# Attention's software pipeline one step shorter: shift and exp four steps after the scores, the product with the values five

## The chip, the core and the metric

One core of a Trainium2 chip runs the whole kernel in one launch. The metric is the device time of that launch in microseconds (us). Engines are named as in the profile: PE is TensorE (matmul), PEld its weight loads, DVE is VectorE, ACT ScalarE, POOL GpSimd, SP SyncE. Each engine works off its own queue of instructions in order and waits on semaphores that other engines raise.

## The reference

Four layers follow each other, each on the normalised sum of all before: a linear-attention time mix over 2,048 tokens of width 256, a feed-forward layer with eight low-rank experts, softmax attention, and a feed-forward layer with eight routed experts. The change is in the third. Cut to what matters, it computes

```
x = _layernorm(x)                      # 2048 tokens, 256 wide
q, k, v = x @ Wq + bq, x @ Wk + bk, x @ Wv + bv       # 16 heads of 128
scores = einsum("bqhd,bkhd->bhqk", q, k) / sqrt(128)
attn = softmax(scores, axis=-1)
out = einsum("bhqk,bkhd->bqhd", attn, v)
x = x + out @ Wo + bo
```

All of it is in float32 with no mask. The weights come as codes and scales that are multiplied on the chip.

## The kernel before, in words

Attention works in 64 units (`U`), each one head with 512 queries (`BT`); four units (`NB`) make a head. A unit has four steps (`CH`), and each step takes 512 keys, four tiles of 128 (`KPC`). One loop over `STEPS` (64 x 4, and 9 more for the tail) stands in the program of each engine, and step `s` issues work of several units at once. In step `s`, unit `u` and block `c` are `divmod(s, 4)`:

- **Scores** of block (u, c) are formed on PE (`score`, L1489). Operands are split into a high and a low part, and `three` (L820) multiplies high by high, high by low and low by high: 12 matmuls of 512 columns in a step, into four PSUM banks. ACT copies them out in two halves (`keep`, L1594), DVE keeps the running maximum of each half (`largest`, L1661), and PE may overwrite a bank only when that is done (semaphore `maxed`).
- **The maximum.** When a unit's four blocks are through, DVE folds the two maxima (`fold_top`, L1673). In the next step (c = 0 of the next unit) PE transposes the result (`turn_top`, L1502), DVE reduces it to one value for each query (`row_max`, L1677), and PE spreads that over all partitions into `psum_m` (`spread_top`, L1510).
- **Shift and exp.** `SUB` steps after the scores, DVE subtracts the maximum from the block in two halves (`shift`, L1654), ACT takes the exponential in place (`exp`, L1603), and ACT copies the first tile of the block, rounded, as its high part (`split_hi`, L1608). POOL sums the exponentials (`add_up`, L1785) and between the two halves makes the low part of the first tile (`split_lo`, L1776).
- **The product with the values.** `PV` steps after the scores PE multiplies the block by the values (`weigh`, L1518): three tiles in plain float32, each in two passes over 512 columns, and the first tile by `three` with the high and low parts. All four blocks add up in the one bank `psum_o`, which the next unit may enter only after ACT and DVE have taken the output's two parts (`out_hi`, L1616, and `out_lo`, L1693).
- **Output.** PE transposes the sums (`sum_rows`, L1538), DVE inverts them (`invert_sums`, L1685), PE multiplies the output by its weights in two halves (`project_out`, L1546), and DVE adds them to `x_tok` (`add`, L1698).

Beside this, PE projects the queries of the next unit in every c = 1 step, the keys of the next head in the four steps of each fourth unit, and the values of the next two heads in eight jobs over seven steps of each eight units (`values`, L1238). These projections, `turn_top`, `sum_rows` and `project_out` take turns in the two halves of `psum_w`; the list `jobs` fixes their order, and each waits (`claim`) until DVE has emptied the half that the last job but one used. The scores of 512 queries against 2,048 keys lie in two buffers, `prob[u % 2]`.

Before the change `SUB` is 5 and `PV` is 6: the shift of a unit's first block comes in step c = 1 of the next unit, one step after the spreading of its maximum, and the product of this block in step c = 2.

Of the kernel before, what the change touches and what calls it, by code (L numbers as in the profile page):

```python
# [1210 lines left out]
def attention(nc, w, x_tok, ident, ln):  # L1211
# [14 lines left out]
    CH = 4  # L1226
    KPC = KT // CH
    U = NH * NB
    SUB, PV = 5, 6
    STEPS = U * CH + 9  # L1230

    PAIRED = (1, 1, 1, 1)
# [19 lines left out]
    for s in range(STEPS):  # L1252
        u, c = divmod(s, CH)
# [18 lines left out]
    with ExitStack() as ctx:  # L1272
# [116 lines left out]
        with ExitStack() as inner:  # L1389
# [51 lines left out]
            with nc.Block() as block:  # L1441
# [20 lines left out]
                def _(pe):  # L1462
# [52 lines left out]
                            last = nc.tensor.transpose(psum_m[:, bass.ts(t, P)], row_top[:, t:t + 1].to_broadcast([P, P]), ident[:])  # L1515
                        last.then_inc(top_spread, 1)

                    def weigh(u, c):  # L1518
                        if u % (2 * NB) == 0:
                            pe.wait_ge(w_free, jobs["v", u // (2 * NB), 2 * c + 1] + 1)  # L1520
                        if c == 0 and u >= 1:
                            pe.wait_ge(oT_lo_ready, u)
                        half = bass.ts(u // NB % 2, HD)
                        for t in range(PAIRED[c], KPC):
                            pe.wait_ge(exp_done, 2 * (u * CH + c) + t // 2 + 1)
                            kt = c * KPC + t
                            nc.tensor.matmul(psum_o[:], v[:, plain_at[kt], half], prob[u % 2][:, kt, :],  # L1527
                                             start=(c == 0 and t == PAIRED[c]), stop=False)
                        pe.wait_ge(p_lo_ready, u * CH + c + 1)
                        slot = (u * CH + c) % 2  # L1530
                        for t in range(PAIRED[c]):
                            kt = c * KPC + t
                            last = three(nc, psum_o[:], v_hi[:, split_at[kt], half], v_lo[:, split_at[kt], half],
                                         p_hi[:, slot, t, :], p_lo[:, slot, t, :],
                                         start=False, stop=(c == CH - 1 and t == PAIRED[c] - 1))
                        last.then_inc(pv_done, 1)
# [22 lines left out]
                    for s in range(STEPS):  # L1559
                        u, c = divmod(s, CH)  # L1560
                        pu, pc = divmod(s - PV, CH)
                        if u < U:
                            score(u, c)
                        if c == 0 and 1 <= u <= U:
                            turn_top(u - 1)
                        if c == 1 and u + 1 < U:
                            project(0, *divmod(u + 1, NB))
                        if s < 3:
                            project(1, 0, s + 1)
                        if u % NB == NB - 1 and u < U - 1:  # L1570
                            project(1, u // NB + 1, c)
                        if c == 2 and 2 <= u < U + 2:
                            sum_rows(u - 2)
                        if 0 <= pu < U:
                            weigh(pu, pc)
                        if c == 0 and 1 <= u <= U:
                            spread_top(u - 1)
                        if c == 3 and 2 <= u < U + 2:
                            project_out(u - 2, 0)
                        if c == 0 and 3 <= u < U + 3:  # L1580
                            project_out(u - 3, 1)
                        g, pairs = values(s)
                        for n in pairs:
                            project_v(g, n)

                @block.scalar
                def _(act):
                    def project_hi(m, h, b):
                        key = ("qk"[m], h, b)
                        act.wait_ge(w_ready, jobs[key] + 1)  # L1590
                        nc.scalar.activation((q_hi, k_hi)[m][:, bass.ts(b % 2 if m == 0 else b, BT)], bank(key), ACT.Identity,
                                             bias=cols[:, m, h:h + 1]).then_inc(hi_ready, 1)

                    def keep(u, c, half):  # L1594
                        n = 2 * (u * CH + c) + half
                        if u >= 2 and half == 0:
                            act.wait_ge(pv_done, (u - 2) * CH + c + 1)
                            act.wait_ge(summed, ((u - 2) * CH + c + 1) * 2)
                        act.wait_ge(scored, n + 1)
                        nc.scalar.activation(pair(u, c, half), psum_s[:, 2 * half:2 * half + 2, :],  # L1600
                                             ACT.Copy).then_inc(kept, 1)

                    def exp(u, c, half):  # L1603
                        act.wait_ge(shifted, 2 * (u * CH + c) + half + 1)
                        part = pair(u, c, half)
                        nc.scalar.activation(part, part, ACT.Exp, scale=SCALE).then_inc(exp_done, 1)  # L1606

                    def split_hi(u, c):  # L1608
                        n = u * CH + c
                        act.wait_ge(exp_done, 2 * n + 1)  # L1610
                        if n >= 2:
                            act.wait_ge(pv_done, n - 1)
                        nc.scalar.activation(p_hi[:, n % 2, 0:PAIRED[c]], prob[u % 2][:, c * KPC:c * KPC + PAIRED[c], :],  # L1613
                                             ACT.Copy).then_inc(p_hi_ready, 1)

                    def out_hi(u):  # L1616
                        act.wait_ge(pv_done, (u + 1) * CH)
                        if u >= 1:
                            act.wait_ge(w_ready, jobs["out", u - 1, 1] + 1)
                        nc.scalar.activation(oT_hi[:], psum_o[:], ACT.Copy).then_inc(oT_hi_ready, 1)  # L1620

                    project_hi(0, 0, 0)
                    project_hi(1, 0, 0)
                    for s in range(STEPS):
                        u, c = divmod(s, CH)
                        eu, ec = divmod(s - SUB, CH)
                        if c == 2 and 2 <= u < U + 2:
                            out_hi(u - 2)
                        for half in range(2):
                            if u < U:  # L1630
                                keep(u, c, half)
                            if 0 <= eu < U:
                                exp(eu, ec, half)
                                if half == 0:
                                    split_hi(eu, ec)
                        if c == 1 and u + 1 < U:
                            project_hi(0, *divmod(u + 1, NB))
                        if s < 3:
                            project_hi(1, 0, s + 1)
                        if u % NB == NB - 1 and u < U - 1:  # L1640
                            project_hi(1, u // NB + 1, c)

                @block.vector
                def _(dve):
# [96 lines left out]
                    for s in range(STEPS):  # L1741
                        u, c = divmod(s, CH)
                        eu, ec = divmod(s - SUB, CH)
                        if 0 <= eu < U:
                            shift(eu, ec, 0)
                        if c == 2 and 2 <= u < U + 2:
                            out_lo(u - 2)
                        if 0 <= eu < U:
                            shift(eu, ec, 1)
                        if u < U:  # L1750
                            largest(u, c, 0)
                        if c == 0 and 1 <= u <= U:
                            row_max(u - 1)
                        if u < U:
                            largest(u, c, 1)
                            if c == CH - 1:
                                fold_top(u)
                        if c == 1 and u + 1 < U:
                            project_lo(0, *divmod(u + 1, NB))
                        if s < 3:  # L1760
                            project_lo(1, 0, s + 1)
                        if u % NB == NB - 1 and u < U - 1:
                            project_lo(1, u // NB + 1, c)
                        if c == 2 and 2 <= u < U + 2:
                            invert_sums(u - 2)
                        if c == 3 and 2 <= u < U + 2:
                            add(u - 2, 0)
                        if c == 0 and 3 <= u < U + 3:
                            add(u - 3, 1)
                        g, pairs = values(s)  # L1770
                        for n in pairs:
                            take_v(g, n)
# [652 lines left out]
```

## Time and profile before

| | us |
|---|---|
| median of 3 runs | 2815.0 |
| lowest, highest | 2806.64, 2819.25 |
| profiled execution | 2814.02 |
| its span, first to last instruction | 2812.1 |
| PE busy | 2670.7 (95%) |
| PEld busy | 1828.5 (65%) |
| DVE busy | 2052.3 (73%) |
| POOL busy | 1852.0 (66%) |
| ACT busy | 1470.5 (52%) |

The attention layer lies between about 505 and 2542 us of the span; the scores of its pipelined loop start near 533. Matmuls are pipelined and their ends are modelled: a record of a matmul reaches past the start of the next, so pitches are read from starts. A plain float32 product of 512 columns is shown as two passes, and a timeline merges alike instructions that follow each other (x6 are three tiles of two passes).

### The profile page before, as it was taken

To read this page: it belongs to the slowest core of one execution; us is meant where nothing else is said; L and a number is where in the kernel's file an instruction comes from. 1 tells how busy PE (TensorE), PEld (TensorE's weight loads), DVE (VectorE), ACT (ScalarE), POOL (GpSimd) and SP (SyncE) were. 2 spreads that over 40 slices of the span, in tenths; PEclk is the share of its full clock that TensorE was granted. 3 is DMA by queue.
4 is the path that set the end of the run, shared out by engine and by line. 5 is a ranking of instruction groups with operands and counts; after the bars stand their busy time and mean duration, and the time that the engine had idled before them with its cause. 6 is when DMAs were issued, how large, how long until landed. Compare 5 with 4: busy or idle time off the path is not lost. (4 is left out here: it accounts for less than half of the span.)

```text
span 2812.1 us, 32141 instructions
## 1 busy us (share of the span) xinstructions
PE 2670.7 (95%) x10762; PEld 1828.5 (65%) x10763; DVE 2052.3 (73%) x2575; ACT 1470.5 (52%) x1818; POOL 1852.0 (66%) x1131
## 2 busy tenths in 40 slices
PE   7886999799999999999999999999999999996898
PEld 2333676566777677767767766776777777654665
DVE  6776443588888888888888888888888888875111
ACT  2323222266656665665666566666656656662122
POOL 2542400368878977887797788779878877895133
PEclk9997899899999999999999999999999999997999
DMA  2001000100000000000000000000000000005421
GB/s 67 0 0 53 0 0 0 38 14 5 16 0 14 16 5 14 4 16 1 14 16 4 10 8 16 1 14 12 8 10 8 8 1 5 1 1 154 163 58 49
DMA packets 58305, 57.84 MB, mean 21 GB/s; under 512 B 8910, under 2 KB 53201, under 8 KB 58162
## 3 DMA queue, kind: packets, MB, share of 16 engines
q1 hardware_dynamic: 55186, 48.79, 6.3%
q0 software_dynamic: 2976, 7.22, 0.9%
q8 instruction: 80, 1.31, 0.2%
q14 instruction: 63, 0.52, 0.1%
HBM read 46.65 MB, written 10.24 MB: 20 GB/s over the span
## 5 line engine op out<-in xcount | busy, mean ns | idle before, releaser
L1600 ACT ACTIVATE at_prob<-at_psum_s 128x1024 f32<-128x1024 f32 x512 | 521.6, 1019 | 609.4 <-PE at_psum_s L824 542.2
L1527 PE MATMUL at_psum_o<-at_prob,at_v 128*128 128x512 f32 x1536 | 703.1, 594 | 1.6 <-issue 1.6
L1671 DVE TENSOR_TENSOR at_top<-at_psum_s,at_top 128x1024 f32<-128x1024 f32 x448 | 547.2, 1221 | 190.8 <-ACT at_prob L1600 187.3
L1658 DVE TENSOR_TENSOR at_prob<-at_prob,at_psum_m 128x1024 f32<-128x1024 f32 x512 | 603.2, 1209 | 0.1
L1796 POOL TENSOR_TENSOR at_acc<-at_acc,at_prob 128x1024 f32<-128x1024 f32 x192 | 455.8, 2374 | 186.7 <-ACT at_prob L1606 182.3
L1606 ACT ACTIVATE at_prob<-at_prob 128x1024 f32<-128x1024 f32 x512 | 538.1, 1051 | 52.9 <-DVE at_prob L1658 52.9
L1800 POOL TENSOR_TENSOR at_acc<-at_acc,at_prob 128x1024 f32<-128x1024 f32 x192 | 487.4, 2539 | 0.0
L1527 PEld LDWEIGHTS at_psum_o<-at_prob,at_v 128*128 128x128 f32 x1536 | 282.4, 190 | 260.9 <-issue 241.3
L822 PE MATMUL at_psum_s<-at_q_hi,at_k_hi 128*128 128x512 f32 x1024 | 400.6, 391 | 5.0 <-DVE at_k_lo L1650 5.0
L823 PE MATMUL at_psum_s<-at_q_lo,at_k_hi 128*128 128x512 f32 x1024 | 400.7, 391 | 0.0
L824 PE MATMUL at_psum_s<-at_q_hi,at_k_lo 128*128 128x512 f32 x1024 | 399.5, 390 | 0.0
L1782 POOL TENSOR_TENSOR at_p_lo<-at_prob,at_p_hi 128x512 fp32r<-128x512 f32 x256 | 334.8, 1308 | 0.0
L1791 POOL TENSOR_TENSOR at_acc<-at_prob 128x1024 f32<-128x1024 f32 x64 | 153.3, 2395 | 182.0 <-ACT at_prob L1606 149.5
L822 PEld LDWEIGHTS at_psum_s<-at_q_hi,at_k_hi 128*128 128x128 f32 x1024 | 192.4, 188 | 43.7 <-DVE at_k_lo L1650 6.4
L824 PEld LDWEIGHTS at_psum_s<-at_q_hi,at_k_lo 128*128 128x128 f32 x1024 | 192.3, 188 | 41.7
L823 PEld LDWEIGHTS at_psum_s<-at_q_lo,at_k_hi 128*128 128x128 f32 x1024 | 192.3, 188 | 35.6
L822 PE MATMUL at_psum_o<-at_p_hi,at_v_hi 128*128 128x512 f32 x256 | 203.2, 794 | 2.7 <-POOL at_p_lo L1782 2.7
L1613 ACT ACTIVATE at_p_hi<-at_prob 128x512 fp32r<-128x512 f32 x256 | 162.0, 633 | 9.3 <-PE at_psum_o L824 1.3
L1707 DVE SCALAR_TENSOR_TENSOR x_tok<-at_psum_w,at_rsum,x_tok 128x256 f32<-128x256 f32 x256 | 111.3, 475 | 63.5 <-PE at_psum_w L824 63.5
L1331 POOL TENSOR_TENSOR at_w_hi<-at_codes,at_scales 128x256 fp32r<-128x256 f32 x32 | 23.8, 743 | 198.2 <-DMA at_scales<-in_at_wq_scales 188.1
L1178 ACT ACTIVATE lf_hidden<-lf_psum_h,lf_b 128x512 f32<-128x512 f32 x64 | 41.1, 686 | 146.4 <-PE lf_psum_h L824 146.4
L822 PE MATMUL at_psum_w<-at_x_hi,at_w_hi 128*128 128x512 f32 x256 | 103.5, 404 | 3.8 <-PEq L65 3.8
(338 smaller groups left out, 4517.2 us busy)
## 6 DMA issues: line engine op xcount, KB each, us to landing
ef_gate_up<-in_ef_gate_up SPq DMA_DIRECT2D x8, 1024.0 KB
ef_down<-in_ef_down SPq DMA_DIRECT2D x8, 512.0 KB
ef_rows_in<-ef_zeros SPq DMA_DIRECT2D x23, 128.5 KB, 5.2
ef_rows<-ef_rows_in SPq DMA_DIRECT2D x23, 128.5 KB, 2.3
x_tok<-in_L_attn_x SPq DMA_DIRECT2D x4, 512.0 KB, 6.9
lf_w<-in_L_ffn_W SPq DMA_DIRECT2D x2, 1024.0 KB, 6.5
at_codes<-in_at_wq_codes SPq DMA_DIRECT2D x16, 128.0 KB, 2.2
at_scales<-in_at_wq_scales SPq DMA_DIRECT2D x64, 32.0 KB, 3.1
```

What stands on the lines that cost most here:

```text
L822: nc.tensor.matmul(out, a_hi, b_hi, start=start, stop=False, **kw)
L823: nc.tensor.matmul(out, a_hi, b_lo, start=False, stop=False, **kw)
L824: return nc.tensor.matmul(out, a_lo, b_hi, start=False, stop=stop, **kw)
L1527: nc.tensor.matmul(psum_o[:], v[:, plain_at[kt], half], prob[u % 2][:, kt, :], start=(c == 0 and t == PAIRED[c]), stop=False)
L1600: nc.scalar.activation(pair(u, c, half), psum_s[:, 2 * half:2 * half + 2, :], ACT.Copy).then_inc(kept, 1)
L1606: nc.scalar.activation(part, part, ACT.Exp, scale=SCALE).then_inc(exp_done, 1)
L1613: nc.scalar.activation(p_hi[:, n % 2, 0:PAIRED[c]], prob[u % 2][:, c * KPC:c * KPC + PAIRED[c], :], ACT.Copy).then_inc(p_hi_ready, 1)
L1658: nc.vector.tensor_tensor(part, part, psum_m[:].unsqueeze(1).to_broadcast([P, 2, BT]), ALU.subtract).then_inc(shifted, 1)
L1671: nc.vector.tensor_tensor(top2[:], part, top2[:], ALU.max).then_inc(maxed, 1)
L1782: nc.gpsimd.tensor_tensor(p_lo[:, n % 2, 0:PAIRED[c]], part, p_hi[:, n % 2, 0:PAIRED[c]].bitcast(F32), ALU.subtract).then_inc(p_lo_ready, 1)
L1796: nc.gpsimd.tensor_tensor(acc2[:], acc2[:], pair(u, c, 0), ALU.add).then_inc(summed, 1)
L1800: nc.gpsimd.tensor_tensor(acc2[:], acc2[:], pair(u, c, 1), ALU.add).then_inc(summed, 1)
```

## The change

`SUB` goes from 5 to 4 and `PV` from 6 to 5, so everything after the scores comes one step earlier. The shift of a unit's first block now falls into the very step (c = 0 of the next unit) in which its maximum is turned and spread. DVE issues these two shifts at the end of that step, behind the maxima, and ACT both exponentials behind both copies. On PE the spreading moves into `weigh`, between its second and third plain tile, and `weigh` comes after `project_out` except in the c = 3 steps, where it comes before it, as it did in all. `out_hi` and `out_lo` move from step c = 2 to c = 1. The value jobs follow `PV` and move one step too, all but the first eight, which keep their steps 2 to 5. `sum_rows`, `invert_sums`, `project_out`, `add` and POOL's splits of weights keep their steps.

```diff
--- before.py
+++ after.py
@@ -1226,7 +1226,7 @@
     CH = 4
     KPC = KT // CH
     U = NH * NB
-    SUB, PV = 5, 6
+    SUB, PV = 4, 5
     STEPS = U * CH + 9
 
     PAIRED = (1, 1, 1, 1)
@@ -1515,7 +1515,7 @@
                             last = nc.tensor.transpose(psum_m[:, bass.ts(t, P)], row_top[:, t:t + 1].to_broadcast([P, P]), ident[:])
                         last.then_inc(top_spread, 1)
 
-                    def weigh(u, c):
+                    def weigh(u, c, between=None):
                         if u % (2 * NB) == 0:
                             pe.wait_ge(w_free, jobs["v", u // (2 * NB), 2 * c + 1] + 1)
                         if c == 0 and u >= 1:
@@ -1524,6 +1524,8 @@
                         for t in range(PAIRED[c], KPC):
                             pe.wait_ge(exp_done, 2 * (u * CH + c) + t // 2 + 1)
                             kt = c * KPC + t
+                            if between is not None and t == PAIRED[c] + 2:
+                                spread_top(between)
                             nc.tensor.matmul(psum_o[:], v[:, plain_at[kt], half], prob[u % 2][:, kt, :],
                                              start=(c == 0 and t == PAIRED[c]), stop=False)
                         pe.wait_ge(p_lo_ready, u * CH + c + 1)
@@ -1571,15 +1573,18 @@
                             project(1, u // NB + 1, c)
                         if c == 2 and 2 <= u < U + 2:
                             sum_rows(u - 2)
-                        if 0 <= pu < U:
+                        spreads = u - 1 if c == 0 and 1 <= u <= U else None
+                        if c == 3 and 0 <= pu < U:
                             weigh(pu, pc)
-                        if c == 0 and 1 <= u <= U:
-                            spread_top(u - 1)
                         if c == 3 and 2 <= u < U + 2:
                             project_out(u - 2, 0)
                         if c == 0 and 3 <= u < U + 3:
                             project_out(u - 3, 1)
                         g, pairs = values(s)
+                        if c != 3 and 0 <= pu < U:
+                            weigh(pu, pc, spreads)
+                        elif spreads is not None:
+                            spread_top(spreads)
                         for n in pairs:
                             project_v(g, n)
 
@@ -1624,12 +1629,19 @@
                     for s in range(STEPS):
                         u, c = divmod(s, CH)
                         eu, ec = divmod(s - SUB, CH)
-                        if c == 2 and 2 <= u < U + 2:
+                        if c == 1 and 2 <= u < U + 2:
                             out_hi(u - 2)
                         for half in range(2):
                             if u < U:
                                 keep(u, c, half)
+                            if c == 0:
+                                continue
                             if 0 <= eu < U:
+                                exp(eu, ec, half)
+                                if half == 0:
+                                    split_hi(eu, ec)
+                        if c == 0 and 0 <= eu < U:
+                            for half in range(2):
                                 exp(eu, ec, half)
                                 if half == 0:
                                     split_hi(eu, ec)
@@ -1741,11 +1753,11 @@
                     for s in range(STEPS):
                         u, c = divmod(s, CH)
                         eu, ec = divmod(s - SUB, CH)
-                        if 0 <= eu < U:
+                        if 0 <= eu < U and ec > 0:
                             shift(eu, ec, 0)
-                        if c == 2 and 2 <= u < U + 2:
+                        if c == 1 and 2 <= u < U + 2:
                             out_lo(u - 2)
-                        if 0 <= eu < U:
+                        if 0 <= eu < U and ec > 0:
                             shift(eu, ec, 1)
                         if u < U:
                             largest(u, c, 0)
@@ -1755,6 +1767,9 @@
                             largest(u, c, 1)
                             if c == CH - 1:
                                 fold_top(u)
+                        if 0 <= eu < U and ec == 0:
+                            shift(eu, 0, 0)
+                            shift(eu, 0, 1)
                         if c == 1 and u + 1 < U:
                             project_lo(0, *divmod(u + 1, NB))
                         if s < 3:
```

## Rows read from the trace of the kernel before

**Rows 1.** Busy us (instructions) by stretch and engine; clock, DMA share, GB/s.

```profile
600.00:850.00 250.00, 249.73 (x1065) 177.54 (x1064) 211.15 (x238) 159.54 (x187) 204.15 (x118) 1.00 0.03 8
...
2498.00:2542.00 44.00, 33.80 (x117) 19.59 (x115) 24.25 (x33) 18.04 (x23) 36.98 (x20) 0.88 0.00 1
```

**Rows 2.** Groups by line, 600 to 2500 us: busy us, mean ns, idle us.

```profile
L1527 PE MATMUL at_psum_o<-at_prob,at_v 128*128 128x512 f32 x1481 | 676.3, 592 | 1.6 <-issue 1.6
```

**Rows 3.** Timeline of PE, a plain unit: start, length, instruction.

```profile
1673.83 0.40 PE L822 MATMUL at_psum_s<-at_q_hi,at_k_hi 128*128 128x512 f32 x1
...
1680.32 0.60 PE L1515 MATMUL at_psum_m<-ident,at_row_top 128*128 128x128 f32 x4
...
1681.45 0.40 PE L822 MATMUL at_psum_s<-at_q_hi,at_k_hi 128*128 128x512 f32 x1
...
1685.58 2.74 PE L1527 MATMUL at_psum_o<-at_prob,at_v 128*128 128x512 f32 x6
...
1688.86 0.39 PE L822 MATMUL at_psum_s<-at_q_hi,at_k_hi 128*128 128x512 f32 x1
...
1692.04 2.74 PE L1527 MATMUL at_psum_o<-at_prob,at_v 128*128 128x512 f32 x6
...
1695.31 0.39 PE L822 MATMUL at_psum_s<-at_q_hi,at_k_hi 128*128 128x512 f32 x1
...
1698.03 2.73 PE L1527 MATMUL at_psum_o<-at_prob,at_v 128*128 128x512 f32 x6
...
1702.00 0.40 PE L822 MATMUL at_psum_s<-at_q_hi,at_k_hi 128*128 128x512 f32 x1
```

**Rows 4.** Timelines of PE and DVE at the loop's start, step 5.

```profile
571.19 0.28 PE L822 MATMUL at_psum_w<-at_wv_hi,at_x_hi 128*128 128x256 f32 x1
...
572.45 0.28 PE L824 MATMUL at_psum_w<-at_wv_hi,at_x_lo 128*128 128x256 f32 x1
...
575.17 0.75 DVE L1650 SCALAR_TENSOR_TENSOR at_q_lo<-at_psum_w,at_cols,at_q_hi 128x512 fp32r<-128x512 f32 x1 [0.30 <-ACT at_q_hi L1591]
...
575.98 0.58 PE L822 MATMUL at_psum_w<-at_wv_hi,at_x_hi 128*128 128x256 f32 x1 [3.25 <-DVE at_q_lo L1650]
...
578.71 0.62 PE L822 MATMUL at_psum_s<-at_q_hi,at_k_hi 128*128 128x512 f32 x1
```

**Rows 5.** Timelines of PE, ACT, DVE and POOL in the tail.

```profile
2503.39 0.63 PE L1507 MATMUL at_psum_w<-ident,at_top 128*128 128x128 f32 x4 [1.16 <-DVE at_top L1675]
...
2505.19 1.06 ACT L1606 ACTIVATE at_prob<-at_prob 128x1024 f32<-128x1024 f32 x1 [3.67 <-DVE at_prob L1658]
...
2506.21 0.68 DVE L1682 TENSOR_REDUCE at_row_top<-at_psum_w 128x4 f32<-128x512 f32 x1
...
2506.81 1.05 ACT L1606 ACTIVATE at_prob<-at_prob 128x1024 f32<-128x1024 f32 x1
...
2513.80 2.37 POOL L1791 TENSOR_TENSOR at_acc<-at_prob 128x1024 f32<-128x1024 f32 x1 [0.17 <-POOL at_acc L1805]
...
2535.48 1.26 POOL L1805 TENSOR_TENSOR at_acc<-at_acc 128x512 f32<-128x512 f32 x1
```

**Rows 6.** Timelines of ACT, DVE and POOL in that plain unit.

```profile
1675.50 1.03 ACT L1600 ACTIVATE at_prob<-at_psum_s 128x1024 f32<-128x1024 f32 x1 [2.21 <-PE at_psum_s L824]
...
1678.16 1.22 DVE L1668 COPY at_top<-at_psum_s 128x1024 f32<-128x1024 f32 x1
...
1679.89 1.21 DVE L1671 TENSOR_TENSOR at_top<-at_psum_s,at_top 128x1024 f32<-128x1024 f32 x1
...
1682.45 2.34 DVE L1658 TENSOR_TENSOR at_prob<-at_prob,at_psum_m 128x1024 f32<-128x1024 f32 x2
...
1686.56 1.05 ACT L1606 ACTIVATE at_prob<-at_prob 128x1024 f32<-128x1024 f32 x1
...
1687.74 2.40 POOL L1791 TENSOR_TENSOR at_acc<-at_prob 128x1024 f32<-128x1024 f32 x1 [0.86 <-ACT at_prob L1606]
...
1690.10 1.30 POOL L1782 TENSOR_TENSOR at_p_lo<-at_prob,at_p_hi 128x512 fp32r<-128x512 f32 x1
```

## The prediction

> **What bounds the kernel now.** I read the busy time by stage first. In the attention stage TensorE (PE) is recorded busy for 249.73 us of a stretch of 250 us, at a granted clock of 1.00; VectorE (DVE) for 211, GpSimd (POOL) for 204, ScalarE (ACT) for 160 [rows 1]. The end of a matmul is modelled, so a busy PE could still hide gaps. The list by line answers this in part: the 1,481 passes of the product with the values show 1.6 us of idle time before them over 1,900 us [rows 2]. The rest comes from the starts in the timeline of one plain unit (a head with 512 queries, in which no keys or values are projected for later): its four steps begin 7.62, 7.41, 6.45 and 6.69 us apart [rows 3]. A step is made of fixed parts: scores 2.72 (1695.31 to 1698.03), the product with the values 3.27 (1692.04 to 1695.31), the output product 0.70 (the step of 6.69 less these two), four transposes about 0.45 (the step of 6.45 less the same two). Such parts add up to the whole step. PE is not late anywhere in it, so the order in which results reach PE costs nothing there.
>
> PE does wait at two ends. At the start it idles 3.25 us before 575.98, until the low half of the queries is made, and the value job behind that gap takes 2.73 us where the one from 571.19 took 1.4 [rows 4]. At the end, from 2498 to 2542 us, PE is busy for 33.80 of 44 us, POOL for 36.98 [rows 1]: there POOL's sums are the bound and run on from the first add of the last unit at 2513.80 to 2536.74 [rows 5].
>
> **The change, part by part.** No instruction is added or removed: the same scores, shifts, exponentials, sums and products in another order. No DMA moves; SP's waits are on weight splits, which keep their steps. So the price of each edit is lateness only. Durations come from the profiled execution: 2,814.02 us, of which 2,812.1 is the span. The median of the runs is 2,815.0, 1.0 above it.
>
> *Start.* The first product with the values comes one step earlier, behind the query projection that ends at 571.19, in the place of the gap. Its six passes take 2.56 us (3.27 less three products of about 0.23), the last three products wait for POOL until about 573.9, and it ends near 574.7. Two value jobs of 1.4 follow, the second no longer held by the queries, whose low half starts at 575.17 as before. The next scores start near 577.5 instead of 578.71 [rows 4]: 1.2 us gained, with one product done in advance.
>
> *End.* After the last scores the last unit's maxima are turned at 2503.39, as before, since their fold is not moved. On DVE the row maximum now stands ahead of the shifts; before, it started only at 2506.21, behind two of them. On PE follow the transposes (0.43), the output product (to 2504.5), four passes of 0.427 (to 2506.2) and the spreading (a record of 0.60: 2506.8). First shift to 2508.0, first exponential from 2508.1, the second 1.62 later and done at 2510.8, POOL's first add at 2510.95 instead of 2513.80. POOL is free by then, as one block less lies behind it. The rest of the tail is POOL's 22.9 us in both [rows 5]. Gain 2.85 us.
>
> *Steady part, small holds.* The 1.6 us of idle time [rows 2] fall on units that also make values. Whether they go is open, since a value job now stands behind an output product whose bank DVE frees only after the shifts. I take no change, bounds -2 and +4.
>
> *Steady part, the new chain.* The chain from maximum to exponential now has to run inside the step that begins a unit and half of the next. I count from the start S of this step. What lay ahead of the spreading ends 6.49 after S; the product (3.27) now comes after it and the output product (0.70) before, so the weighing starts at 3.92, four passes end at 5.63, and the spreading is recorded done at 6.23 [rows 3]. DVE is free by then: ACT's copy of the scores starts 1.67 after S and takes 1.03, and DVE's copy, row maximum and second maximum, 2.94 together (1678.16 to 1681.10), end at 5.64. Two shifts (2.34) run from 6.27 to 8.61, exponentials from 7.5 to 10.2 (the pitch of [rows 5]). POOL's first add starts 0.13 later (1687.61 to 1687.74), the low part of the probabilities 2.36 after that and lasts 1.30: ready at 13.97 [rows 6]. PE wants it in the next step, 4.13 after its start (1681.45 to 1685.58) plus six passes: 7.62 + 4.13 + 2.56 = 14.31. The margin is 0.34 us; loading the weights for it needs a part. A second reckoning agrees: the margin before is 3.2 us (1691.40 to 1694.60), the exponential comes 3.6 us earlier, the need 6.46, which leaves 0.3.
>
> The cover is just enough. Behind the waiting product on PE stand the next scores, and ACT, DVE and POOL wait for those. The wait would recur in 41 of 63 units: in 15 PE projects keys in the first step, in 7 it has two value jobs there, and these push the need back by 1.4 us or more. Each 0.1 us costs 4 us. Bounds for a unit: 0 (PE has no gap there that could go, so a gain is excluded) and 0.4 (the chain late by twice the margin). I take 0.1, near the row that gives a margin about zero: +4 us. Other margins of this kind (the last unit's output must leave the accumulator before the weighing; POOL splits weights ahead of some remainders) get 5 us at the upper end only.
>
> Sum: 2,814.0 - 1.2 - 2.85 + 4 = 2,814 us, no change (within 0.5%, 14 us, about what a measurement of this kernel tells from none). Ends: -4 - 2 gives 2,808, and -4 + 16.4 + 4 + 5 gives 2,835.
>
> **A rule weighed.** Weight loads are busy for 177.54 of 250 us, 71%, matmuls for 249.73 [rows 1]. The Trainium skill ("Perfetto Trace Analysis", Identifying the Most-Contended Engine) says that matmul busy time is a poor measure of the distance to the limit, and the share of weight loads a good one; by it PE has 29% in hand, and a shorter pipeline could gain. The starts of [rows 3] speak against it here: parts of fixed length fill the step, and loads are short beside passes of 0.43 us.
>
> **Rivals.**
> - *Late remainder* (slower). The low part of a unit's first block on POOL is later than reckoned, and PE waits for it in each unit's second step. With a wait of 0.6 us, 41 units cost 25 us, less the ends' 4: 2,835. It counts as slower from 0.44 us on (18 us less 4). For it: a margin near zero at the end of nine operations on four engines, one of them (the spreading) in the middle of a product on PE. Against it: lengths that repeat to a few hundredths, and parts counted at full record length.
> - *DVE late for the scores* (slower). In the second step ACT copies scores only after both exponentials and the output's high half, about 10.7 after S instead of 9.3; its second copy then ends near 14.2 and DVE's second maximum near 15.4, while the scores' second half wants the bank at 16.4. Margin 1 us; were it 1.5 us late, 0.5 x 63 less 4: 2,842.
> - *PE not at its limit* (faster). If the busy PE hides waits for results that come earlier now, the steps shorten: 1% of 1,900 us is 19 us, with the ends 2,791. Against it the starts of [rows 3].
> - *Ends hidden anyway.* Start and tail give nothing, as another engine ends last: 2,818, inside the forecast's band.
>
> **How the numbers follow.** Forecast with the hidden ends 0.80, late remainder 0.13, DVE late 0.03, PE not at its limit 0.04. So faster 0.04, same 0.80, slower 0.16. The range goes from 2,804 (the lower end less 4, as single runs spread from 2,806.64 to 2,819.25) to 2,834, the upper end, and leaves out the longer part of the late remainder.
>
> **What would show it.** Right: plain steps still begin 7.6, 7.4, 6.45 and 6.7 us apart, the low part of the first block ends just before its product in the second step, the gap before 575.98 is filled, and POOL's first add of the last unit comes about 13 us after the last scores instead of 15.7. Wrong: a recurring wait of PE for POOL's remainder in second steps (late remainder), waits of the scores for DVE (DVE late), or steps below 7.4 and 6.45 us (PE not at its limit).

## The result, and the profile after

The changed kernel takes 2931.5 us (median of 4 runs, 2914.71 to 2945.32) against 2816.3 of before: ratio 1.0414, 95% interval 1.0348 to 1.0479. It is 4% slower, where no change (2,814 us) was forecast and the range ended at 2,834. The profiled execution took 2917.81 us with a span of 2915.9.

The windows of attention come first: the 250 us of [rows 1], and the tail (busy us and instructions of PE, PEld, DVE, ACT, POOL; granted clock, DMA share, GB/s).

```profile
600.00:850.00 250.00, 239.67 (x993) 169.07 (x992) 210.51 (x223) 151.11 (x177) 192.37 (x111) 0.98 0.03 7
2608.00:2652.00 44.00, 34.62 (x123) 20.86 (x122) 24.40 (x32) 18.13 (x22) 37.16 (x20) 0.93 0.00 1
```

PE lost 10 us of 250 in the steady part and issued 72 matmuls fewer; the tail is no busier or idler than before. What PE waits for is in the list by line (whole span: busy us, mean ns, idle us before and what ended it), with the product of [rows 2] for comparison (600 to 2600 us).

```profile
L1687 DVE TENSOR_TENSOR at_top<-at_top 128x512 f32<-128x512 f32 x64 | 164.6, 2572 | 2.2
L1507 PE MATMUL at_psum_w<-ident,at_top 128*128 128x128 f32 x256 | 43.3, 296 | 57.4 <-DVE at_top L1687 57.4
```

```profile
L1529 PE MATMUL at_psum_o<-at_prob,at_v 128*128 128x512 f32 x1466 | 684.2, 596 | 0.0
```

The transposes of the maxima (L1507) wait 57 us for `fold_top` (L1687). Before, the same 64 folds took 1,425 ns each and these transposes waited 1.2 us (whole span):

```profile
L1675 DVE TENSOR_TENSOR at_top<-at_top 128x512 f32<-128x512 f32 x64 | 91.2, 1425 | 2.2
L1507 PE MATMUL at_psum_w<-ident,at_top 128*128 128x128 f32 x256 | 38.3, 272 | 1.2 <-DVE at_top L1675 1.2
```

The 2,572 ns are no slower fold but a mixture: 13 of the 64 took 5.71 to 7.82 us, ten of them 7.75 to 7.82.

One of these ten, in the timelines of DVE, POOL and PE (start, length, instruction):

```profile
1672.15 1.23 DVE L1683 TENSOR_TENSOR at_top<-at_psum_s,at_top 128x1024 f32<-128x1024 f32 x1 [1.02 <-ACT at_prob L1605]
1673.41 7.77 DVE L1687 TENSOR_TENSOR at_top<-at_top 128x512 f32<-128x512 f32 x1
```

```profile
1671.65 2.41 POOL L1815 TENSOR_TENSOR at_acc<-at_acc,at_prob 128x1024 f32<-128x1024 f32 x1
1674.01 0.74 POOL L1333 TENSOR_TENSOR at_codes<-at_codes,at_scales 128x256 f32<-128x256 f32 x1
1674.71 2.40 POOL L1811 TENSOR_TENSOR at_acc<-at_acc,at_prob 128x1024 f32<-128x1024 f32 x1
1677.05 1.28 POOL L1797 TENSOR_TENSOR at_p_lo<-at_prob,at_p_hi 128x512 fp32r<-128x512 f32 x1
1678.27 2.35 POOL L1815 TENSOR_TENSOR at_acc<-at_acc,at_prob 128x1024 f32<-128x1024 f32 x1
1680.70 1.60 POOL L1820 TENSOR_TENSOR at_acc<-at_acc 128x512 f32<-128x512 f32 x1
```

```profile
1681.32 1.08 PE L1507 MATMUL at_psum_w<-ident,at_top 128*128 128x128 f32 x4 [4.78 <-DVE at_top L1687]
```

The fold stands still through five POOL instructions whose records meet without a gap. The first gap is 0.08 us long (1680.62 to 1680.70), before the instruction that waits for POOL's own last sum; the fold ends 0.56 us behind it, and PE has idled for 4.78 us. Before, the fold of the same unit was asked for 0.1 us after the start of a low part and got in behind it, while the next sum was long (2.84 us):

```profile
1611.74 1.74 DVE L1675 TENSOR_TENSOR at_top<-at_top 128x512 f32<-128x512 f32 x1
```

```profile
1611.64 1.28 POOL L1782 TENSOR_TENSOR at_p_lo<-at_prob,at_p_hi 128x512 fp32r<-128x512 f32 x1
1612.89 2.84 POOL L1800 TENSOR_TENSOR at_acc<-at_acc,at_prob 128x1024 f32<-128x1024 f32 x1
```

The wait of PE costs more than its own length. The changed kernel's windows around it:

```profile
1676.50:1681.50 5.00, 0.22 (x2) 0.21 (x2) 5.00 (x3) 1.02 (x1) 4.92 (x4) 0.84 0.00 0
1682.00:1686.00 4.00, 4.00 (x14) 3.41 (x14) 2.82 (x3) 0.00 (x0) 0.99 (x2) 0.50 0.16 45
```

In the idle 5 us the granted clock falls (0.84 on average), and for the next 4 us PE is granted 0.50 (1.2 of 2.4 GHz): the products for the keys start 0.43 us apart there (1682.63 and 1683.06) and 0.23 us apart in the next step (1694.40 and 1694.63). The step that holds this wait takes 16.46 us instead of 9.12, so 7.3 us are lost by a wait of 4.78; in the ten units with the longest folds it takes 15.5 to 16.8.

The changed parts themselves went as worked out. A plain unit, PE and POOL, and the loop's start and the tail (they answer to [rows 3 to 6]):

```profile
1716.19 0.40 PE L822 MATMUL at_psum_s<-at_q_hi,at_k_hi 128*128 128x512 f32 x1
...
1723.81 0.40 PE L822 MATMUL at_psum_s<-at_q_hi,at_k_hi 128*128 128x512 f32 x1
...
1730.21 0.70 PE L822 MATMUL at_psum_o<-at_p_hi,at_v_hi 128*128 128x512 f32 x1
...
1731.22 0.39 PE L822 MATMUL at_psum_s<-at_q_hi,at_k_hi 128*128 128x512 f32 x1
...
1737.68 0.39 PE L822 MATMUL at_psum_s<-at_q_hi,at_k_hi 128*128 128x512 f32 x1
```

```profile
1726.51 2.40 POOL L1806 TENSOR_TENSOR at_acc<-at_prob 128x1024 f32<-128x1024 f32 x1 [6.95 <-ACT at_prob L1611]
1728.86 1.30 POOL L1797 TENSOR_TENSOR at_p_lo<-at_prob,at_p_hi 128x512 fp32r<-128x512 f32 x1
```

```profile
576.42 2.74 PE L1529 MATMUL at_psum_o<-at_prob,at_v 128*128 128x512 f32 x6
...
582.43 0.40 PE L822 MATMUL at_psum_s<-at_q_hi,at_k_hi 128*128 128x512 f32 x1
...
2618.34 0.63 PE L1507 MATMUL at_psum_w<-ident,at_top 128*128 128x128 f32 x4 [1.14 <-DVE at_top L1687]
```

```profile
2619.00 0.69 DVE L1694 TENSOR_REDUCE at_row_top<-at_psum_w 128x4 f32<-128x512 f32 x1
```

```profile
2626.25 2.36 POOL L1806 TENSOR_TENSOR at_acc<-at_prob 128x1024 f32<-128x1024 f32 x1 [3.27 <-ACT at_prob L1611]
...
2647.90 1.26 POOL L1820 TENSOR_TENSOR at_acc<-at_acc 128x512 f32<-128x512 f32 x1
```

Plain steps still begin 7.62, 7.41 and 6.46 us apart; the low part is ready at 1730.16, 0.05 before its product starts. The weight load of that product waits for it, 0.35 us in this unit, and recurs in the list of waits (600 to 2600 us: us in all, times, longest):

```profile
PEld at_psum_o L822 <- POOL at_p_lo L1797: 16.9, 53, 0.4
```

No step is longer for it: the six plain passes ahead last until about 1730.51 (1727.95 and 2.56), and the load ends at 1730.40.

To see where the 100 us lie I took, from the starts of the scores on PE, the length of each of the 255 steps, in every profile. "Key units" are the 15 in which keys are projected (four steps each), "value stretches" the 7 of ten steps in which value jobs run; the last column runs from the start of the last scores to the span's end. The kernels are those of the experiments below.

| us | first 6 steps | key units | value stretches | other steps | from last scores |
|---|---|---|---|---|---|
| before | 45.93 | 505.8 | 583.1 | 827.8 | 316.7 |
| before, second profile | 45.95 | 508.1 | 583.0 | 827.9 | 307.3 |
| before, one-operand fold | 46.25 | 505.8 | 582.1 | 829.0 | 306.7 |
| changed | 44.53 | 604.3 | 584.7 | 839.0 | 305.5 |
| changed, one-operand fold | 44.70 | 528.1 | 581.7 | 828.9 | 303.6 |
| the same, keys first | 44.71 | 507.5 | 581.5 | 828.7 | 303.5 |

98.5 us were lost in key units and 11.1 in other steps, most of the latter in two first steps of 12.57 instead of 7.62. In the last column the first profile of before is long in the last layer, which the change does not touch: 275.3 us after POOL's last sum of attention, 264.8 to 266.7 in the other five. One wait of POOL for a DMA there (`ef_before`) took 55.3 us, and 45.4 to 46.7 in the ten other profiles.

### The profile page after: what moved, and what is told of

Its sections match the earlier page's. It is cut to its first block and busy times, and to the rows that moved or that the text cites. A ratio compares the mean times of both kernels' runs of the same rounds, so it can differ in the third digit from the quotient of the medians.

```text
span 2915.9 us, 32141 instructions
## 1 busy us (share of the span) xinstructions
PE 2706.6 (93%) x10762; PEld 1844.6 (63%) x10763; DVE 2138.4 (73%) x2575; ACT 1468.0 (50%) x1818; POOL 1847.6 (63%) x1131
## 5 line engine op out<-in xcount | busy, mean ns | idle before, releaser
L1529 PE MATMUL at_psum_o<-at_prob,at_v 128*128 128x512 f32 x1536 | 717.9, 597 | 4.6 <-DVE at_oT_lo L1707 4.6
L822 PEld LDWEIGHTS at_psum_s<-at_q_hi,at_k_hi 128*128 128x128 f32 x1024 | 192.2, 188 | 45.4 <-DVE at_k_lo L1662 6.4
L1687 DVE TENSOR_TENSOR at_top<-at_top 128x512 f32<-128x512 f32 x64 | 164.6, 2572 | 2.2
L822 PE MATMUL at_psum_w<-at_x_hi,at_w_hi 128*128 128x512 f32 x256 | 110.6, 432 | 20.3 <-DVE at_k_lo L1662 16.3
```

The lines of the kernel that those rows point to most:

```text
L822: nc.tensor.matmul(out, a_hi, b_hi, start=start, stop=False, **kw)
L1687: nc.vector.tensor_tensor(top[:], top2[:, 0], top2[:, 1], ALU.max).then_inc(top_ready, 1)
```

## The experiments

**The fold with one SBUF operand.** The theory: the fold is a maximum with both operands in SBUF, and POOL's sums keep it out of SBUF. The Trainium skill ("SBUF — State Buffer", SBUF: two separate sides, and Who interferes with whom) states such a rule: a VectorE instruction with two SBUF inputs shares a read interface with GpSimd, the one that starts first holds it for its whole length, and a reduction never contends on trn2.

```diff
-nc.vector.tensor_tensor(top[:], top2[:, 0], top2[:, 1], ALU.max)...
+nc.vector.tensor_reduce(top[:], top2[:].rearrange("p j n -> p n j"), AX.X, ALU.max)...
```

> Theory (the fold is shut out): in the changed kernel the fold of the maxima, a VectorE maximum with both operands in SBUF, cannot start while GpSimd runs its sums back to back; 13 folds take 5.7 to 7.8 us instead of 1.4. This kernel is the changed one with the fold written as a tensor_reduce over the same two halves, one SBUF operand. If the two operands are what shuts it out, the folds take about 1.2 us each, none over 2, the waits of the transposes of the maxima (56 + 61 us) go, and the time falls by about 90 us, to 2,840 (2,825 to 2,855). Rival (the shortened chain itself, or a GpSimd that is late with its low part, keeps PE waiting; the long folds are a symptom of late scores): the form of the fold makes no difference, 2,915 to 2,945. Rival (VectorE has too little time in the last step of a unit, whatever it reads): the fold stays long, 2,915 to 2,945.

Measured: 2826.0 us (ratio to before 1.0045, interval 1.0031 to 1.0059), 105 below the changed kernel. All 64 folds now cost the same, and the transposes no longer wait:

```profile
L1687 DVE TENSOR_REDUCE at_top<-at_top 128x512 f32<-128x1024 f32 x64 | 80.8, 1263 | 2.2
L1507 PE MATMUL at_psum_w<-ident,at_top 128*128 128x128 f32 x256 | 38.3, 272 | 1.0 <-DVE at_top L1687 1.0
```

By steps the fold cost 76.2 in key units, 3.0 in value stretches and 10.0 elsewhere, 89 us in the profiled execution; 56 of them are the waits of the transposes (13 times, 600 to 2600 us). The forecast of 2,840 was too high by 14. It took about 90 us, read from one execution of 2917.8, off the median of 2931.5, and the changed kernel's runs spread over 31 us, which would be some four long folds at 7.3 us a step (an estimate).

**A pause of GpSimd.** Here the fold is left as it was; POOL waits for it at the place of the 7.8-us folds (`at` counts the 16 steps of a head, and 11 is the last step of its third unit, ahead of the key unit).

```diff
 eu, ec = divmod(s - SUB, CH)
+if at == 11 and s < U * CH:
+    pool.wait_ge(top_ready, s // CH + 1)
 if 0 <= eu < U:
     add_up(eu, ec)
```

> The changed kernel, its fold left as it is (two SBUF operands); one wait added: in the last step of every fourth unit, where the 7.8-us folds were, GpSimd begins its next block of sums only once the fold is done. Theory (the fold needs a pause of GpSimd, nothing else): these folds take about 1.2 to 2.2 us, the first steps of the units that project keys fall from 15.5-16.7 to 9.1 us, 71 to 76 us are saved in all; the one or two 5.7-us folds of other units may stay, as may the keys' 20 us: 2,850 (2,835 to 2,865). Rival (GpSimd is late, or the chain is too short, and PE waits for its low part): holding GpSimd up makes it worse, above 2,931.

Measured: 2853.9 us (1.0157, 1.0127 to 1.0188), as the theory said: holding POOL up made the kernel 78 us faster. The first of the ten longest folds, now:

```profile
738.58 1.94 DVE L1687 TENSOR_TENSOR at_top<-at_top 128x512 f32<-128x512 f32 x1
```

```profile
736.85 2.42 POOL L1815 TENSOR_TENSOR at_acc<-at_acc,at_prob 128x1024 f32<-128x1024 f32 x1
739.20 0.76 POOL L1333 TENSOR_TENSOR at_codes<-at_codes,at_scales 128x256 f32<-128x256 f32 x1
740.59 2.40 POOL L1811 TENSOR_TENSOR at_acc<-at_acc,at_prob 128x1024 f32<-128x1024 f32 x1 [0.63 <-DVE at_top L1687]
```

It still misses the boundary at 739.2 and runs in POOL's pause. All 16 folds at this place take 1.95 us or less, and the 15 first steps of key units 9.12 to 9.14. Two folds of 8.05 and 8.08 stand in units without the pause.

**The keys first.** The second steps of key units take 10.12 us instead of 8.77. In the list of waits (us in all, times, longest) of the changed kernel, 600 to 2600 us:

```profile
DVE at_k_lo L1662 <- ACT at_k_hi L1596: 37.2, 30, 2.2
PE at_psum_w L822 <- DVE at_k_lo L1662: 16.3, 15, 1.1
```

```diff
 # ScalarE, and VectorE likewise with project_lo and the shifts
+if c == 0 and u % NB == NB - 1 and u < U - 1:
+    project_hi(1, u // NB + 1, c)
 if c == 0 and 0 <= eu < U:
     ...two exponentials
-if u % NB == NB - 1 and u < U - 1:
+if c > 0 and u % NB == NB - 1 and u < U - 1:
     project_hi(1, u // NB + 1, c)
```

> The changed kernel, with one order changed in the 15 units that project keys: in their first step ScalarE makes the high half of the keys ahead of the two exponentials, and VectorE the low half ahead of the two shifts. Theory (the second step of these units, 10.12 us instead of 8.77, waits for the bank of the keys, which the low half frees only after the moved exponentials): these steps return to about 8.8 us, 15 x 1.35 = 20 us less, 2,911 (2,895 to 2,930, since the long folds still scatter). Rival (the step is longer because GpSimd's low part is late there): no change, 2,931, and the steps stay at 10.1 us.

Measured alone: 2880.4 us (1.0220, 1.0176 to 1.0265), below the expected range. The steps are back at 8.76 to 8.80 as the theory said. The other 30 us of the 51 are not accounted for: in the profiled executions, which lie 25 us apart, 13 folds took over 5 us before this edit and 14 with it, and of the other executions there is no trace. On the kernel whose folds don't scatter:

> The changed kernel with the fold as a reduction and the keys' halves ahead of the exponentials and shifts, without the earlier addition. Theory (the keys' order is worth 15 x 1.35 = 20 us by itself, the addition in value units nothing: there the two steps of 11.04 + 8.79 only became 10.44 + 9.56): 2,807 (2,803 to 2,811), as with the addition moved. Rival (the addition is worth the 4 us that its first step suggests, 7 x 0.6): 2,811 or more.

Measured: 2805.4 us (0.9962, 0.9950 to 0.9974). Key units fall from 528.1 to 507.5, by 20.5 us, as expected. With the third edit, the output's addition ahead of the shifts in 7 steps:

> The changed kernel with the fold as a reduction, the keys' halves ahead of the exponentials and shifts, and, in the 7 units that make values in their first step, the addition of the output ahead of the shifts. Theory (three separate losses, about 90, 20 and 7 us, and a gain of 1.4 + 2.5 us at the two ends): all three go, the steady part is as long as before the change, and the ends' gain is left: 2,812 (2,803 to 2,822), no difference from before that can be told. Rival (the shorter pipeline itself costs PE time in plain units, hidden now behind the long folds): 2,830 or more. Rival (with the holds gone PE had time in hand): below 2,800.

Measured: 2807.4 us (0.9970, 0.9959 to 0.9981). The two other losses are away; the addition is worth nothing (value stretches 582.9 with it, 581.5 without). A loss of 7 us in value units, which I had read from one step (11.45 instead of 10.47), does not exist: value jobs moved by a step, and the ten steps together changed by 1.6 in the seven stretches, of which the long folds alone make 3.0.

**Before, with the same fold.**

> The kernel before the change, with the fold as a reduction. Theory (before the change every fold found a gap in GpSimd's work, at most 1.76 us): nothing to gain, the same within 5 us of before. Rival (the form of the fold is worth something by itself, for instance because the folds of before also kept PE waiting): faster by over 14 us, in which case the gain of the first kernel says nothing about the change.

Measured: 2807.6 us (0.9972, 0.9959 to 0.9986), 6.6 below before and a little more than the 5 expected. Its steps are those of before. So I profiled before again:

> The kernel before, unchanged, for a second profile: the fold as a reduction made it 6.6 us faster, though no fold of its profile was long. If folds of before are shut out in some executions (one costs 5 to 8 us), a fold over 5 us may show in this profile, and attention is longer than 1,963 us from its first score to its last; if the difference lies in the last layer (275 us after the end of attention in the profile of before, 265 in those of the other kernels), attention is 1,963 us long and the last layer between 265 and 275 us.

Measured: 2811.8 us in the one run, and one fold is long, though not over 5 us; attention is 1,965.0 us long. The fold was asked for at the start of a low part and let in only behind this, a sum and a weight split:

```profile
2231.59 4.75 DVE L1675 TENSOR_TENSOR at_top<-at_top 128x512 f32<-128x512 f32 x1
```

Its step took 11.29 instead of 9.01. Before had the hazard too: one fold of 128 in two profiles. Both once more, side by side on one chip:

> The kernel before with the fold as a reduction, a second time, beside the next one on one chip. Theory (executions of the kernel before now and then have a fold shut out, as in its second profile): again about 6 us faster than before, ratio 0.997 to 0.999. Rival (chance of the first comparison): the ratio's interval holds 1.

> The changed kernel with the fold as a reduction and the keys' halves first, a second time. Theory (with both losses away the change is worth what its ends give: 1.5 us at the start and 3.2 us from the last scores on, less 0.8 us in the steady part, by the two profiles): 4 us below the kernel before with the same fold. Rival (the steady part loses more than the profiles show): not below it.

Measured: 2807.1 us (0.9976, 0.9964 to 0.9987) and 2805.2 us (0.9967, 0.9953 to 0.9980). The gain of the fold in the kernel before is real; one long fold, 2.3 us in its step, doesn't fill 6.6, so part of it is unexplained. The mended change is 1.9 us below, by intervals that overlap: of the expected 4 us no more than the sign is seen.

**The port by itself.** Two kernels that leave out the whole computation measure the fold beside GpSimd alone.

> The disputed cost by itself; nothing of the reference is computed. GpSimd runs seven sums of 128x1024 without a pause, forty times. At a start in the second sum that moves by about 0.08 us from one time to the next, VectorE copies from PSUM and then runs one maximum over 128x512: 24 times with both operands in SBUF, 8 times as a reduction with one SBUF operand of 128x1024, 8 times with one operand in PSUM and one in SBUF. Theory (two SBUF operands shut VectorE out while GpSimd runs, and the first boundary between two GpSimd instructions lets it in or not by the phase at which it asks): among the 24 some end just after the second sum (up to 3 us), others only after the seventh (over 10 us), with a lot of nothing in between; the 16 others take 0.6 to 1.3 us each at every phase. Rival (any VectorE instruction is slowed beside GpSimd): the three forms are slowed alike. Rival (it is shut out until the next boundary, always): all 24 take at most 2.4 + 0.7 us, and the long folds of the changed kernel need another cause.

Measured, by line (busy us, mean ns): two operands in SBUF, a reduction, one operand in PSUM.

```profile
L2391 DVE TENSOR_TENSOR pr_top<-pr_top 128x512 f32<-128x512 f32 x24 | 38.8, 1618 | 0.0
L2393 DVE TENSOR_REDUCE pr_top<-pr_top 128x512 f32<-128x1024 f32 x8 | 9.8, 1221 | 0.0
L2396 DVE TENSOR_TENSOR pr_top<-pr_psum,pr_top 128x512 f32<-128x512 f32 x8 | 5.4, 680 | 0.0
```

The 24 fall evenly from 2.60 to 0.68 us as the request comes later in the sum: each waits until the sum ends and gets in there. The others don't notice POOL. So two SBUF operands are what is held up, but "until the next boundary, always" holds here, and the four boundaries that the fold shown above missed need more.

> Nothing of the reference is computed. In the earlier measurement of the port by itself all 24 folds got in at the first boundary, so what makes them miss several in the kernel is open. Here GpSimd runs the kernel's own order (sum in place, low part, sum, weight split of 128x256, sum, low part, sum, and after a wait on itself the fold of the sums), and the fold with two SBUF operands is asked for at 32 phases about 0.06 us apart: behind a copy from PSUM; behind a maximum like that of the kernel, with the wait for it; and the same with ScalarE copying in SBUF all the while. Theory A (the order of unlike GpSimd instructions, with its waits, is enough): in all three groups some folds end only at the last instruction's wait, 5 us or more. Theory B (the maximum ahead of it is needed): none in the first group. Theory C (other engines' traffic is needed): only in the third. Theory D (something of the kernel that none of these has): all get in at the first boundary, at most 2.5 + 0.7 us.

Measured: theory D. All 96 take 2.57 to 0.68 us, in the three groups alike.

```profile
L2430 DVE TENSOR_TENSOR pr_top<-pr_top 128x512 f32<-128x512 f32 x96 | 153.2, 1596 | 2.2
```

Only three of the 96 were asked for 1.73 to 1.80 us after the start of the sum. In the changed kernel 14 folds ahead of key units were, and 10 of these were shut out. At this share three would all get in by luck with a chance of 2% (an estimate), so the result is likely, but not certain, to mean that something of the kernel is missing here.

## Why the prediction was wrong

- *What bounds the kernel.* Right: PE, in steps of fixed parts.
- *Start,* 1.2 us: right, 1.4 (45.93 to 44.53).
- *End,* 2.85 us: right in size. From the end of the last scores to POOL's first add 13.2 us (2613.07 to 2626.25; 15.7 before), to the end of the sums 36.1 instead of 38.6: 2.5.
- *Small holds,* -2 to +4: right. The value stretches grew by 1.6, but 3.0 of the fold lie in them; with the one-operand fold in both kernels they are as long (582.1 and 581.7).
- *The new chain:* the low part was reckoned ready 13.97 us after the unit's start and was (1716.19 to 1730.16). The wait for it fell on the weight load alone, so the +4 us for it were not needed. *Late remainder* and *DVE late for the scores* did not come, nor did *PE not at its limit*: with both losses mended the plain steps are still as long, as the rows had said against the measure by weight loads.
- *The range:* its upper end, 2,834, is 2,835 by the terms it is added up from.
- *What failed first* is the opening of "the change part by part": "No instruction is added or removed", "So the price of each edit is lateness only. Durations come from the profiled execution". I kept every duration. But the change moves POOL's sums by a step against the scores, and the fold, of which I had said for the last unit that it is not moved, then asks for SBUF at another point of them. In the units ahead of the key units, by the trace of before, it asked at the start of a low part and got in behind it (1.75 us in all); now it asks 1.75 us after the start of a sum. Its price rose from 1.4 us in the mean to 7.8 in ten units and 5.7 in three: 89 of the 103.8 us by which the spans differ. The experiments with the reduction and with the pause show it.
- *What failed second* is the sentence on the 15 units in which "PE projects keys in the first step": I asked only whether the low part of the probabilities still comes in time there. Of the keys' own bank I did not ask. Their high half stands behind the two exponentials on ACT, their low half behind the two shifts on DVE, and the query projection of the next step waits for that bank: 20.5 us. What is queued behind the moved shifts and exponentials I had followed for the scores, not for the keys.
- The rest balances, by the profiled executions: 89.2 + 20.5 of loss; 1.7 in key units that stays with both mended; 0.3 less in the other steps of the loop; 1.4 and 2.5 of gain at the ends; 8.6 by which the last layer was longer in the first profile of before; and 5.1 ahead of the loop, whose first scores start at 537.9 instead of 532.8. This last is no effect of the change: in the eleven profiles of the kernels here that start lies between 532.8 and 540.4, in kernels with the longer pipeline as in those with the shorter. It adds up to the 103.8 but for rounding.
- With the two losses mended the changed kernel lies 1.9 to 2.2 us below before with the same fold, by intervals that overlap. The sum without its +4 had put it 4 us below before.

## What to carry to other kernels

Moving work in time can change how long an untouched instruction takes, so list ahead of a move which VectorE instructions read two SBUF operands while GpSimd runs, and give them one (a reduction over both halves, or an operand in PSUM). A mean hides such a hold: look at the longest instances of a line, not at its mean. For each wait that moves later, list what stands behind it on ScalarE and VectorE as well, and whose bank that frees.

## What the runs showed of the hardware

A fold that misses one boundary can miss several, and the same request ends either way. This one asked 1.76 us after the start of its sum, as the ten long ones did (1.73 to 1.80):

```profile
1011.99 1.21 DVE L1687 TENSOR_TENSOR at_top<-at_top 128x512 f32<-128x512 f32 x1
```

```profile
1010.23 2.41 POOL L1815 TENSOR_TENSOR at_acc<-at_acc,at_prob 128x1024 f32<-128x1024 f32 x1
1012.59 1.20 POOL L1333 TENSOR_TENSOR at_codes<-at_codes,at_scales 128x256 f32<-128x256 f32 x1
```

It got in at the boundary, and POOL's next instruction took 1.20 us instead of 0.74. The rule of the Trainium skill ("SBUF — State Buffer", SBUF: two separate sides), by which the loser waits for the other's instruction, agrees with the 120 folds measured by themselves, and not with the long ones here, which lost to five in a row. What decides it stays open: the order of POOL's instructions, the maximum ahead of the fold and ScalarE's copies did not bring it about (96 folds without a case, few of them at this place in a sum). PE's traffic, DMAs and the exponentials were not tried. An end that is open from one execution to the next fits the spread of the changed kernel's four runs, 31 us, against some 4 us in ten with the reduction (2823.14 to 2827.26).
